# A streamed matmul with row sums: a looped TensorE body on a ring of 4, 3 and 2 chunks, sums shared by GpSimd and VectorE

**Profile.** The page is one execution under the profiler, slowest core; times in us unless marked ns, Lnnn a source line. Parts: engine busy times, 40 slices in busy tenths (PEclk is TensorE's granted clock), DMA queues, the critical chain, the costliest instruction groups (busy, mean ns, idle before and its releaser), DMA issues.

```text
span 140.2 us, 1419 instructions
## 1 busy us (share of the span) xinstructions
PE 109.0 (78%) x628; PEld 31.9 (23%) x628; DVE 81.6 (58%) x44; ACT 1.9 (1%) x3; POOL 1.2 (1%) x8
## 2 busy tenths in 40 slices
PE   0019999979779878878878977977979977999880
PEld 0003222312212312312321321321323321232120
DVE  0000747746746846846845945945655955998633
ACT  3000000000000000000000000000000000000010
POOL 3000000000000000000000000000000000000000
PEclk9999999999999999999999999999999999999997
DMA  5999999999999999999999999999999999999302
GB/s 149 407 447 417 432 437 427 442 412 442 417 432 432 422 437 422 417 442 422 427 432 422 442 422 417 437 417 447 417 417 447 412 442 395 420 417 381 93 0 75
DMA packets 4438, 54.81 MB, mean 391 GB/s; under 512 B 496, under 2 KB 752, under 8 KB 1232
## 3 DMA queue, kind: packets, MB, share of 16 engines
q1 hardware_dynamic: 4288, 54.59, 92.7%
q10 hardware_dynamic: 144, 0.13, 0.3%
HBM read 54.45 MB, written 0.26 MB: 390 GB/s over the span
## 4 chain that ended last, share of the span: by engine, by line
DMA 85%; PE 8%; DVE 4%; issue 1%; SPq 0%; DVEq 0%
DMA ring<-in_packed_dram 85%; PE acc L134 6%; DVE wide_sum L182 2%; PE sum_ps L143 2%; DVE tail_sum L193 1%; PE flip L170 0%; DVE scaled L213 0%; DVE result L218 0%; SPq L121 0%; DVEq L36 0%; DVE positive L204 0%; DVEq L86 0%; SPq L110 0%
## 5 line engine op out<-in xcount | busy, mean ns | idle before, releaser
L134 PE MATMUL acc<-ring 128*64 128x512 f32 x392 | 92.7, 614 | 27.1 <-DMA ring<-in_packed_dram 27.1
L182 DVE TENSOR_TENSOR wide_sum<-wide_sum,ring 128x3072 f32<-128x3072 f32 x15 | 50.4, 3358 | 27.6 <-DMA ring<-in_packed_dram 27.6
L134 PEld LDWEIGHTS acc<-ring 128*64 128x64 f32 x392 | 26.6, 140 | 81.9 <-issue 54.0
L193 DVE TENSOR_TENSOR tail_sum<-tail_sum,ring 128x1024 f32<-128x1024 f32 x20 | 24.5, 1225 | 9.6 <-DMA ring<-in_packed_dram 8.9
L143 PE MATMUL sum_ps<-ring,ones 128*32 128x256 f32 (+1 forms) x200 | 16.0, 391 | 0.0
L182 DVE TENSOR_TENSOR wide_sum<-ring 128x3072 f32<-128x3072 f32 x1 | 3.4, 3358 | 15.0 <-DMA ring<-in_packed_dram 15.0
L143 PEld LDWEIGHTS sum_ps<-ring,ones 128*32 128x32 f32 (+1 forms) x200 | 3.9, 108 | 20.3 <-issue 20.3
L226 ACT COPY acc_sb<-acc 128x256 f32<-128x256 f32 x2 | 0.6, 376 | 133.2 <-PE acc L134 133.2
L193 DVE TENSOR_TENSOR tail_sum<-ring 128x1024 f32<-128x1024 f32 x1 | 1.2, 1226 | 1.8 <-DMA ring<-in_packed_dram 1.8
L200 DVE STREAM_TRANSPOSE turned<-sum_ps 128x256 f32<-128x256 f32 x1 | 0.5, 451 | 2.3 <-PE sum_ps L143 2.3
L143 PE MATMUL sum_ps<-wide_sum,ones 128*32 128x256 f32 x24 | 1.5, 379 | 0.0
(11 more groups left out here) (7 smaller groups left out, 0.8 us busy)
## 6 DMA issues: line engine op xcount, KB each, us to landing
ring<-in_packed_dram SPq DMA_DIRECT2D x22, 2176.0 KB, 42.1
ring<-in_packed_dram SPq DMA_DIRECT2D x3, 1088.0 KB, 37.3
ring<-in_packed_dram SPq DMA_DIRECT2D x3, 544.0 KB, 27.3
ring<-in_packed_dram SPq DMA_DIRECT2D x1, 408.0 KB, 19.8
out_dram<-result SPq DMA_DIRECT2D x1, 128.0 KB, 1.8
out_dram<-result ACTq DMA_DIRECT2D x1, 128.0 KB, 1.8
```

Source lines behind the costliest of these rows:

```text
L134: mm = nc.tensor.matmul(acc[DIM * h:DIM * (h + 1), :], slot(n)[0:k, c, BATCH:WIDTH], slot(n)[0:k, c, HALF * h:HALF * (h + 1)], start=n == ...
L182: nc.vector.tensor_tensor(wide_sum[:], before, slot(n)[:, 0:ADDED, 0:BATCH], ALU.add).then_inc(wide_added, 1)
L193: nc.vector.tensor_tensor(tail_sum[:], before, slot(n)[:, c, 0:BATCH], ALU.add).then_inc(tail_added, 1)
```

**Starting point.**

| what | value |
|---|---|
| median of 3 runs | 141.93 us |
| the profiled execution | 141.97 us, its span 140.2 us |
| PE, PEld, DVE, ACT, POOL busy | 109.0, 31.9, 81.6, 1.9, 1.2 us |
| DMA | 54.81 MB, 391 GB/s in the mean |
| input queue q1 | 4288 packets, 92.7% of 16 engines' span |
| chain that ended last | DMA 85%, PE 8%, DVE 4% |
| mean granted TensorE clock | 0.993 |

**Computes.**

```python
# r_inputs: (1024, 12500) float32, embeddings: (12500, 64) float32
out = jnp.matmul(inputs, embeddings)
s = jnp.sum(inputs, axis=-1, keepdims=True)
out = jnp.where(s > 0, out / s, jnp.zeros_like(out))
```

**Change tried.**

- SyncE first loads a head of 84 rows, then 30 body tiles of 4, 3, 2, 4, 3, 2, ... chunks through a ring of three buffers of those sizes, then seven single chunks, each into a buffer of its own.
- TensorE multiplies only; its 30 body tiles are a hardware loop of ten turns over the three slots.
- GpSimd adds the last chunk of each body tile, and two singles, into a sum in SBUF. VectorE adds the other chunks, one at a time, the head and four singles into a running sum in PSUM, its last add going to SBUF. TensorE reduces the two sums and the last single with ones, ahead of the last product.
- The mask is applied to the 128x8 factors in place of the 128x512 result.

```diff
-CHUNK_TILE = 4
-BODY = 22
-WIDE = 17
-SIZES = [CHUNK_TILE] * BODY + [2] * 3 + [1] * 4
-LAST_ROWS = 96
-SLOTS = 9
-ROWS_PADDED = P * (sum(SIZES) - 1) + LAST_ROWS
+BUCKETS = 12500
+BATCH = 1024
+DIM = 64
+HALF = BATCH // 2
+WIDTH = BATCH + DIM
+FIRST_ROWS = BUCKETS % P
+RING = [4, 3, 2]
+SLOTS = len(RING)
+TURNS = 10
+SINGLES = 7
+BODY = TURNS * SLOTS
...
+    add("head", 1, FIRST_ROWS, WIDTH)
+    for n in range(BODY):
+        add("body", RING[n % SLOTS], P, RING[n % SLOTS] * WIDTH)
+    for _ in range(SINGLES):
+        add("single", 1, P, WIDTH)
...
-        ring = [sb(f"ring{i}", [P, C, WIDTH]) for i in range(SLOTS)]
-        wide_sum = sb("wide_sum", [P, ADDED, BATCH])
-        tail_sum = sb("tail_sum", [P, BATCH])
+        ring = [sb(f"ring{j}", [P, c, WIDTH]) for j, c in enumerate(RING)]
+        head_x = sb("head_x", [P, WIDTH])
+        single = [sb(f"single{i}", [P, WIDTH]) for i in range(SINGLES)]
+        pool_sum = sb("pool_sum", [P, BATCH])
+        dve_sum = sb("dve_sum", [P, BATCH])
...
+        run_sum = ps("run_sum", [P, BATCH])
...
+        POOL_SINGLES = [1, 3]
+        DVE_SINGLES = [i for i in range(SINGLES) if i not in POOL_SINGLES and i != LAST]
+
+
+        def dve_count(n):
+            return sum(RING[m % SLOTS] - 1 for m in range(n + 1)) - 1
+
+        def pool_count(n):
+            return max(n, 1)
...
         @block.sync
         def _(sp):
-            for n in range(TILES):
+            sp.dma_start(head_x[0:FIRST_ROWS, :], source(head)).then_inc(head_landed, 16)
+            for n in range(BODY):
                 if n >= SLOTS:
                     sp.wait_ge(multiplied, n - SLOTS + 1)
-                    wait_added(sp, n - SLOTS)
-                at, k, size = P * sum(SIZES[:n]), rows_of(n), SIZES[n]
-                sp.dma_start(slot(n)[0:k, 0:size, :],
-                             packed[at:at + k * size, :].rearrange("(p c) w -> p c w", c=size)
+                    sp.wait_ge(dve_added, dve_count(n - SLOTS))
+                    sp.wait_ge(pool_added, pool_count(n - SLOTS))
+                sp.dma_start(ring[n % SLOTS][:].rearrange("p c w -> p (c w)"), source(body[n])
                              ).then_inc(landed[n % SLOTS], 16)
+            for i in range(SINGLES):
+                sp.dma_start(single[i][:], source(singles[i])).then_inc(single_landed[i], 16)
...
-            def multiply(n, c):
-                k = rows_of(n)
+            def multiply(row, rows=P, first=False, last=False):
                 for h in range(2):
-                    mm = nc.tensor.matmul(acc[DIM * h:DIM * (h + 1), :], slot(n)[0:k, c, BATCH:WIDTH],
-                                          slot(n)[0:k, c, HALF * h:HALF * (h + 1)],
-                                          start=n == 0 and c == 0, stop=n == LAST)
+                    mm = nc.tensor.matmul(acc[DIM * h:DIM * (h + 1), :], row[0:rows, BATCH:WIDTH],
+                                          row[0:rows, HALF * h:HALF * (h + 1)], start=first, stop=last)
                 return mm
 
             def sum_rows(x, first=False, last=False):
-                k = x.shape[0]
                 by_group = x.rearrange("p (h u g i) -> p g u h i", h=2, g=GROUPS, i=QUAD)
                 for g in range(GROUPS):
-                    mm = nc.tensor.matmul(sum_ps[QUAD * g:QUAD * (g + 1), :], ones[0:k], by_group[:, g],
+                    mm = nc.tensor.matmul(sum_ps[QUAD * g:QUAD * (g + 1), :], ones[:], by_group[:, g],
                                           start=first, stop=last)
                 return mm
 
-            pe.wait_ge(ones_ready, 1)
-            for n in range(LAST):
-                wait_landed(pe, n)
-                for c in range(SIZES[n]):
-                    mm = multiply(n, c)
-                c = summed_by_pe(n)
-                if c is not None:
-                    mm = sum_rows(slot(n)[:, c, 0:BATCH], first=n == 0)
-                mm.then_inc(multiplied, 1)
-                if n == FLUSH_AFTER:
-                    pe.wait_ge(wide_added, wide_count(WIDE - 1))
-                    for c in range(ADDED):
-                        sum_rows(wide_sum[:, c, :])
-            pe.wait_ge(tail_added, tail_count(LAST - 1))
-            sum_rows(tail_sum[:])
-            wait_landed(pe, LAST)
-            multiply(LAST, 0).then_inc(product_ready, 1)
-            sum_rows(slot(LAST)[0:LAST_ROWS, 0, 0:BATCH], last=True).then_inc(sums_ready, 1)
+            pe.wait_ge(head_landed, 16)
+            multiply(head_x, FIRST_ROWS, first=True)
+            with pe.Fori(0, TURNS, 1) as turn:
+                for j in range(SLOTS):
+                    pe.wait_ge(landed[j], 16 * turn + 16)
+                    for c in range(RING[j]):
+                        mm = multiply(ring[j][:, c, :])
+                    mm.then_inc(multiplied, 1)
+            for i in range(LAST):
+                pe.wait_ge(single_landed[i], 16)
+                multiply(single[i])
+                if i == LAST - 2:
+                    pe.wait_ge(ones_ready, 1)
+                    pe.wait_ge(pool_added, pool_count(BODY - 1) + len(POOL_SINGLES))
+                    sum_rows(pool_sum[:], first=True)
+            pe.wait_ge(dve_added, dve_count(BODY - 1) + 1 + len(DVE_SINGLES))
+            sum_rows(dve_sum[:])
+            pe.wait_ge(single_landed[LAST], 16)
+            sum_rows(single[LAST][:, 0:BATCH], last=True).then_inc(sums_ready, 1)
+            multiply(single[LAST], last=True).then_inc(product_ready, 1)
...
-            for n in range(1, WIDE):
-                if n == 1:
-                    wait_landed(dve, 0)
-                else:
-                    dve.wait_ge(wide_added, wide_count(n - 1))
-                wait_landed(dve, n)
-                before = slot(0)[:, 0:ADDED, 0:BATCH] if n == 1 else wide_sum[:]
-                nc.vector.tensor_tensor(wide_sum[:], before, slot(n)[:, 0:ADDED, 0:BATCH],
-                                        ALU.add).then_inc(wide_added, 1)
+
             done = 0
-            for n in range(WIDE, LAST):
-                wait_landed(dve, n)
-                for c in added(n):
-                    if n == WIDE and c == 0:
-                        continue
-                    if done:
-                        dve.wait_ge(tail_added, done)
-                    before = tail_sum[:] if done else slot(WIDE)[:, 0, 0:BATCH]
-                    nc.vector.tensor_tensor(tail_sum[:], before, slot(n)[:, c, 0:BATCH],
-                                            ALU.add).then_inc(tail_added, 1)
-                    done += 1
+
+            def add(to, x, before=run_sum):
+                nonlocal done
+                k = x.shape[0]
+                if done:
+                    dve.wait_ge(dve_added, done)
+                nc.vector.tensor_tensor(to[0:k], before[0:k], x, ALU.add).then_inc(dve_added, 1)
+                done += 1
+
+            for n in range(BODY):
+                dve.wait_ge(landed[n % SLOTS], 16 * (n // SLOTS + 1))
+                for c in range(1 if n == 0 else 0, RING[n % SLOTS] - 1):
+                    add(run_sum, ring[n % SLOTS][:, c, 0:BATCH], run_sum if done else ring[0][:, 0, 0:BATCH])
+            dve.wait_ge(head_landed, 16)
+            add(run_sum, head_x[0:FIRST_ROWS, 0:BATCH])
+            for i in DVE_SINGLES:
+                dve.wait_ge(single_landed[i], 16)
+                add(dve_sum if i == DVE_SINGLES[-1] else run_sum, single[i][:, 0:BATCH])
...
-            def over_block(t, b):
-                return t[:, b].unsqueeze(2).broadcast_to((P, BLOCKS // 2, DIM))
-
+            dve.wait_ge(factor_zeroed, 1)
             dve.wait_ge(scale_ready, 2)
-            parts = [slice(0, BLOCKS // 2), slice(BLOCKS // 2, BLOCKS)]
-            for f, b in enumerate(parts):
+            nc.vector.copy_predicated(factor[:], positive[:], inverse[:]).then_inc(factor_ready, 1)
+            dve.wait_ge(factor_ready, 1)
+            for f, b in enumerate((slice(0, BLOCKS // 2), slice(BLOCKS // 2, BLOCKS))):
                 dve.wait_ge(flipped, f + 1)
-                nc.vector.tensor_tensor(scaled[:, b, :], flip[f].rearrange("p (j d) -> p j d", d=DIM),
-                                        over_block(inverse, b), ALU.mult).then_inc(scaled_ready, 1)
-            dve.wait_ge(result_zeroed, 1)
-            for f, b in enumerate(parts):
-                dve.wait_ge(scaled_ready, f + 1)
-                nc.vector.copy_predicated(result[:, b, :], over_block(positive, b),
-                                          scaled[:, b, :]).then_inc(result_ready, 1)
+                nc.vector.tensor_tensor(result[:, b, :], flip[f].rearrange("p (j d) -> p j d", d=DIM),
+                                        factor[:, b].unsqueeze(2).broadcast_to((P, BLOCKS // 2, DIM)), ALU.mult
+                                        ).then_inc(result_ready, 1)
...
+            def add(x, to=None):
+                nonlocal done
+                if done:
+                    pool.wait_ge(pool_added, done)
```

(84 more changed lines are left out.)

7 lines of the change are left out of this document (1 added, 6 removed).

**Estimate beforehand.** The prediction took the input stream to bound the kernel: 141.9 + 1.6 (start bubble) - 0.6 (tail) = 142.9 us, less some of the bubble spared by the early head, gave 142.4 us, range 139.6 to 147.5.

**After the run.** Slower: a run takes 12.3% more time than it did.

The changed kernel takes 159.75 us (median of 4 runs, 158.67 to 161.26) where the kernel before took 142.12 us in the same comparison: a ratio of 1.123, interval 1.119 to 1.128. It lost 17.6 us. The profiled execution took 158.67 us, its span 156.6 us.

What follows compares the result with a forecast made beforehand.

Steps and rivals of the forecast that it cites:

- The stream bounds the kernel, at 1.30 us a chunk: Steady stretch: VectorE waits for each four-chunk transfer, every 5.19 us, so a chunk arrives in 1.30 us and no engine decides.
- When the slot of four lands, five chunks or 6.50 us of stream are still asked for: Ring, at the four-chunk slot's landing: only five of nine chunks stay requested, 5 x 1.30 = 6.50 us of stream.
- The slot is free after 3.75 us: Four-chunk slot: its slowest reader frees it, VectorE's three adds at 3.75 us against TensorE's sixteen matmuls at 3.65 us.
- The refill flows 1.8 us after its issue: Four-chunk slot's refill: flows 1.8 us after issue, as a small transfer took to land, so about 5.55 us after the landing.
- Slack of 0.95 us, ten times over: Four-chunk slot, each of ten turns: refill flows at about 5.55 us against 6.50 us of stream, some 0.95 us to spare.
- A bubble of 1.6 us once, at the start, less 0.5 us for the early head: Start: first sixteen matmuls at 6.33 us plus 1.8 overrun 6.50 by 1.6 us, once; the head's early arrival may spare some.
- GpSimd's add takes 2.3 us: GpSimd's add of 128x1024: estimated 2.3 us, scaled by width from its 128x128 select of 0.29 us; shorter than the other readers.
- If uneven queues or the loop's waits eat another 0.5 us a turn, 147 us: Slow case, in the loop: slack lost by another 0.5 us a turn, ten turns add 5 us; slower by over 1%: chance 0.40.
- Tail: 0.6 us gained: Tail: masked copy of 0.43 us leaves the path, 0.57 us of sums goes ahead of the last product; 0.6 us gained.

**Why the prediction was wrong.**

The main cause of the 17.6 us: in every turn of the ring the input stream runs dry, because the refill of the four-chunk slot is asked for too late. With the ring doubled (and the loop taking five turns over six slots) the kernel took 140.13 us; with the same nine chunks split 3, 3, 3 it took 141.27 us, level with the kernel before.

The forecast was 142.4 us, in a range of 139.6 to 147.5 us; 159.75 us was measured. By steps:

- *The stream bounds the kernel, at 1.30 us a chunk.* This held. Every variant whose stream stayed at 426 to 427 GB/s came back to 140 or 141 us, and the changed kernel pays for each hole in it.
- *When the slot of four lands, five chunks or 6.50 us of stream are still asked for.* This failed. By one such landing, at 52.65 us, the stream had moved 52.65 us x 346 GB/s = 18.2 MB of the 20.4 MB asked for (36 chunks of 0.557 MB and the head), so 2.2 MB or 5.2 us at 427 GB/s were left. The tiles that had landed whole made 17.6 MB, so 0.6 MB of the later transfers were in before the landing of this one was known.
- *The slot is free after 3.75 us.* This failed. The sixteen matmuls took 5.38 us; the granted clock was 0.67 in the 5.1 us from the landing, a mixture of the levels 1.2 and 2.4 GHz, after TensorE had waited 3.88 us for the stream. The prediction had the slow matmuls of the start (6.33 us) in hand, but charged them once; they took 5.2 us or more before every refill of this slot. That each hole keeps TensorE slow and so makes the next one is argued, not shown: with the ring doubled and no holes, sixteen matmuls took 5.38 us in some turns and 3.65 us in others.
- *The refill flows 1.8 us after its issue.* This failed too. That was the landing of one 128 KB store behind the end of the stream. Here the stream was whole again 2.84 us after the issue, and the refill landed 8.27 us after it, some 3 us more than the 5.2 us that its four chunks take in the stream.
- *Slack of 0.95 us, ten times over.* So there was none: in that turn 5.2 us of stream stood against 5.38 + 2.84 us, and the turns behind it look the same, with nine refills of this slot in all. At full clock, 3.8 + 2.84 us would by this sum still be 1.4 us too much. With TensorE cut to one chunk a tile, so that VectorE's adds freed the slot after 3.8 us, the kernel took 152.03 us; with one add left out as well, so that it was free after 2.5 us, 143 to 146 us. By those runs the low clock makes up at most 7.7 us of the loss (the run with one chunk also freed the other two slots earlier), and the ring itself some 10 us. Extra matmuls that held the full clock in some turns gained nothing, 158.71 us.
- *A bubble of 1.6 us once, at the start, less 0.5 us for the early head.* Sized too small. The first turn, from 10.88 to 25.78 us, took 3.2 us more than the 11.7 us of nine chunks. Its refill was asked for at 17.33 us, right behind GpSimd's first add (14.87 to 17.23 us): that add takes the last chunks of the first two tiles, so it waits for the second landing, which the prediction did not count. No run shows the 0.5 us.
- *GpSimd's add takes 2.3 us.* It took 2.36 us. The figure was scaled from another, narrower operation, so its closeness is partly luck.
- *If uneven queues or the loop's waits eat another 0.5 us a turn, 147 us.* The form was right, a loss in every turn, but it was sized at 0.5 us in place of 1.9 us and put down to other causes. The loop had no part in it; written out, the kernel took 162.05 us.
- *Tail: 0.6 us gained.* Nearly right. From the end of VectorE's last add to the end of the first half of the result, the kernel before runs from 133.44 to 137.63 us and the changed one from 150.29 to 154.05 us, 0.43 us less. With the ring doubled the change as a whole gains 1.6 us. Where the rest of that comes from was not tried; the stream's end is one candidate, which in the kernel before thins out over 3 us (226, 138 and 104 GB/s from 129 to 132 us) and with the ring doubled over one (418, then 200 GB/s from 129 to 131 us).

The chain rows of the changed kernel's tail (start us, us, what), which stand behind the last point; the last add began at 149.06 us and took 1.23 us:

```profile
150.54 1.00 PE sum_ps L148 x16
151.54 1.03 PE acc L141 x4
...
153.63 0.42 DVE result L217
```

**What to carry to other kernels.**

For a ring, compare two numbers at its largest slot: the stream still to come when that slot's landing is known, and the time from that landing to the refill's first bytes. Take both from a trace of a loaded queue, leave out what has already flowed, and use the slowest time that any reader shows anywhere in the trace: here the slow matmuls of the start came back in every turn. With few chunks in the ring, even slots served better than a large one beside small ones: 3, 3, 3 did with nine chunks what 4, 3, 2 could not.

**What the runs showed of the hardware.**

- Two matmuls with 64 columns of weights each, on the two column halves of the array, run side by side: without the second half the matmuls of four chunks took 5.36 us, with it 5.38 us. The Trainium skill, page "TensorEngine Tiling (Array Packing)", section "When to Use Tiling", names a stationary operand of at most 64 columns as the case for two column tiles; the trace agrees.
- GpSimd's add of 128x1024 float32 took 2.36 us and VectorE's 1.23 us, a ratio of 1.92. With VectorE's running sum in PSUM the two ran at the same time without a cost that shows: GpSimd's adds took 2.35 to 2.38 us however long VectorE worked beside them, and VectorE's 1.232 us against 1.225 us in the kernel before, where GpSimd added nothing. The Trainium skill, page "GPSIMD Engine Reference", section "Elementwise — side-by-side cycle accounting", gives 1.96 for an add twice as wide; the trace is close to it.
- VectorE's add took 1.232 us with its sum in PSUM and 1.225 us with its sum in SBUF in the kernel before: PSUM cost nothing worth counting.
